# Stages behind an attention, batch by batch: norms and heads of one batch beneath products of the other, weights split within the attention

### What is the reference?

```python
x = x + L0_xattn(layernorm(x), ctx, ctx)   # 16 heads of 32 over one shared key and value head
#   qh = q @ w_q; k, v = split(concat(mem, kv) @ w_kv); softmax(qh k^T / sqrt(32)) v; @ w_concat
x = x + L0_attn(layernorm(x))              # linear attention: qkv = x @ w_qkv + b_qkv
#   q, k = elu(q) + 1, elu(k) + 1; out = q (k^T v) / (q . sum(k) + 1e-8); @ w_proj + b_proj
x = x + L0_ffn(x)                          # 8 experts, the best 2 of softmax, silu(x Wu) * (x Wv) @ Wo
```

### What was edited?

Concat weights: the high part is copied by GpSimd during the first batch's attention, the low part subtracted by VectorE in four rounds of it, and the high part then moved by DMA to where the concat stage reads it. Heads of the first batch: the reciprocal and, for each of four tiles, an addition and a multiplication are put between rounds of the second batch's attention on VectorE; two of these tiles are turned before the last value products. Tiles 6 and 7 of the heads and the low parts of the query/key/value weights are made by GpSimd. The weights and x are reloaded earlier, x in two parts of three and five tiles. Both later norms work by batches: statistics of four tiles, then normalized on ScalarE (scale and bias) in place of VectorE, turned between products of the other batch. In the expert stage an output product comes one half step later in TensorE's order, and the eight comparisons per gate operation become one wide operation. The core of the diff:

```diff
+    sp.wait_ge(s["wc_split"], DC)
+    sp.wait_ge(s["scores_ready"], BATCH_STEPS)
+    load(wc_hi.bitcast(F32), wc_early.bitcast(F32), s["wc_moved"])
+    load_wqkv(0)
+    load(wproj_sb, w_proj.rearrange("(c p) n -> p c n", p=P), s["wproj_loaded"])
+    sp.wait_ge(s["prob_slot_free"], last_whole[0, MIXED] + 1 + NP)
+    load(resid[:, 0:X_FIRST], x_dram[:, 0:X_FIRST], s["x_back0"])
     sp.wait_ge(s["prob_slot_free"], last_whole[B - 1, MIXED] + 1 + NP)
-    for b in range(B):
-        load(resid[:, b * LT:(b + 1) * LT], x_dram[:, b * LT:(b + 1) * LT], s[f"x_loaded{b}"])
-    sp.wait_ge(s["heads_ready"], TT)
-    for i in range(3):
-        load(wqkv_sb[i], w_qkv.rearrange("(c p) n -> p c n", p=P)[:, :, i * D:(i + 1) * D], s["late_loaded"])
-    load(wproj_sb, w_proj.rearrange("(c p) n -> p c n", p=P), s["late_loaded"])
+    load(resid[:, X_FIRST:TT], x_dram[:, X_FIRST:TT], s["x_back1"])
+    sp.wait_ge(s["scores_ready"], ALL_STEPS)
+    load_wqkv(1)
+    load_wqkv(2)
...
+    pool.wait_ge(s["wc_loaded"], 16)
+    pool.wait_ge(s["qparts_loaded1"], 16 * 12)
+    pool.wait_ge(s["box_loaded1"], 32)
+    for c in range(DC):
+        pool.wait_ge(s["prob_slot_free"], NP * (WC_FROM + WC_EVERY * c))
+        nc.gpsimd.tensor_copy(wc_early[:, c], wc_sb[:, c]).then_inc(s["wc_high"], 1)
+    pool.wait_ge(s["late_rec"], 1)
+    for n, t in enumerate(POOL_TILES):
+        us = slice(H, 2 * H)
+        head = heads_of(t)
+        nc.gpsimd.tensor_tensor(head, sums_of(t, slice(0, DH)), sums_of(t, slice(LOW, OC)), ALU.add).then_inc(s["late_sums"], 1)
+        pool.wait_ge(s["late_sums"], n + 1)
+        nc.gpsimd.tensor_tensor(head, head, sum_rec[:, us, t % LT:t % LT + 1].broadcast_to([P, H, DH]), ALU.mult)\
+            .then_inc(s["late_heads"], 1)
+    for part in range(3):
+        pool.wait_ge(s["wqkv_high"], part + 1)
+        nc.gpsimd.tensor_tensor(wqkv_lo[part], wqkv_sb[part], wqkv_hi[part].bitcast(F32), ALU.subtract)\
+            .then_inc(s["wqkv_split"], 1)
...
+    def batch_std(k, b):
+        tiles = slice(b * LT, (b + 1) * LT)
+        act.wait_ge(s["bn_done"], 2 + (k - 1) * B + b)
+        nc.scalar.activation(std[:, tiles], mv[:, tiles, 1], ACT.Sqrt).then_inc(s["std_done"], 1)
+    def normalize_tile(k, t):
+        act.wait_ge(s["middle_ready"], (k - 1) * B + t // LT + 1)
+        nc.scalar.activation(normed[k, t // LT][:, t % LT], resid[:, t], ACT.Identity, bias=middle[:, t:t + 1],
+                             scale=rstd[:, t:t + 1]).then_inc(s["normalized"], 1)
+    def tokens_above(k, b):
+        for c in range(DC):
+            act.wait_ge(s["xT_tp"], turned_before(k, b) + c + 1)
+            nc.scalar.copy(feat_hi[:, c, b * L:(b + 1) * L], psum[:, tokens_banks[k, b][c], :]).then_inc(s["xT_copied"], 1)
...
+    heads_high(0)
+    heads_high(1)
+    copy_sums(B - 1, MIXED - 1)
+    copy_sums(B - 1, MIXED)
+    nc.scalar.activation(warm[:, 0:1], ones[:, 0:1], ACT.Sqrt).then_inc(s["root_table_loaded"], 1)
+    wqkv_above(0)
+    for t in range(2, 5):
+        heads_high(t)
+    wqkv_above(1)
+    heads_high(5)
+    batch_std(1, 0)
+    heads_high(6)
+    normalize_tile(1, 0)
+    normalize_tile(1, 1)
+    heads_high(7)
+    normalize_tile(1, 2)
+    normalize_tile(1, 3)
+    act.wait_ge(s["concat_mm"], LT)
+    wqkv_above(2)
+    tokens_above(1, 0)
+    batch_std(1, 1)
+    for t in range(LT, TT):
+        normalize_tile(1, t)
+    act.wait_ge(s["bias_loaded"], 64)
+    query_exponential(0)
+    query_exponential(1)
+    tokens_above(1, 1)
...
+    linear_high(5)
+    batch_std(2, 0)
+    normalize_tile(2, 0)
+    normalize_tile(2, 1)
+    linear_high(6)
+    normalize_tile(2, 2)
+    normalize_tile(2, 3)
+    linear_high(7)
+    expert_high(3)
+    tokens_above(2, 0)
+    batch_std(2, 1)
+    for t in range(LT, TT):
+        normalize_tile(2, t)
...
+    def batch_statistics(k, b):
+        tiles = slice(b * LT, (b + 1) * LT)
+        for t in range(b * LT, (b + 1) * LT):
+            last = nc.vector.bn_aggr(mv[:, t], bn6[:, t])
+        link(last)
+        nc.vector.tensor_scalar(mv[:, tiles, 1], mv[:, tiles, 1], EPS_LN, None, ALU.add).then_inc(s["bn_done"], 1)
+    def batch_middle(k, b):
+        tiles = slice(b * LT, (b + 1) * LT)
+        dve.wait_ge(s["std_done"], 2 + (k - 1) * B + b)
+        link(nc.vector.reciprocal(rstd[:, tiles], std[:, tiles]))
+        nc.vector.scalar_tensor_tensor(middle[:, tiles], mv[:, tiles, 0], -1.0, rstd[:, tiles], ALU.mult, ALU.mult)\
+            .then_inc(s["middle_ready"], 1)
...
+    def concat_weights_below(c):
+        dve.wait_ge(s["wc_high"], c + 1)
+        low_part(wc_lo[:, c], wc_sb[:, c], wc_early[:, c]).then_inc(s["wc_split"], 1)
+    def reciprocals(b):
+        us = slice(b * H, (b + 1) * H)
+        dve.wait_ge(s["out_slot_free"], 2 + (b + 1) * SPLIT)
+        dve.wait_ge(s["whole_slot_free"], b + 1)
+        return nc.vector.reciprocal(sum_rec[:, us], sums[:, us, :, ONE])
+    def add_sums(t):
+        nc.vector.tensor_tensor(heads_of(t), sums_of(t, slice(0, DH)), sums_of(t, slice(LOW, OC)), ALU.add)\
+            .then_inc(s["sums_done"], 1)
+    def finish_heads(t):
+        us = slice(t // LT * H, (t // LT + 1) * H)
+        dve.wait_ge(s["sums_done"], t + 1)
+        nc.vector.tensor_tensor(heads_of(t), heads_of(t), sum_rec[:, us, t % LT:t % LT + 1].broadcast_to([P, H, DH]),
+                                ALU.mult).then_inc(s["heads_ready"], 1)
+    def beside(b, r):
+        if b == 0:
+            c, at = divmod(r - WC_FROM - 2, WC_EVERY)
+            if at == 0 and 0 <= c < DC:
+                concat_weights_below(c)
+        else:
+            k, at = divmod(r - HEADS_FROM, HEADS_EVERY)
+            if r == HEADS_FROM:
+                link(reciprocals(0))
+            elif at == 0 and 0 < k <= 2 * LT:
+                (add_sums if k % 2 else finish_heads)((k - 1) // 2)
...
         for i in range(ROUNDS - 1):
             low_parts(i * NP + b * BATCH_STEPS, ((1, 2), (3, 2), (5, 2), (7, 2)))
+            beside(b, i)
         low_parts(b * BATCH_STEPS + (ROUNDS - 1) * NP, ((1, 1), (2, 2), (4, 2), (6, 2)))
-    dve.wait_ge(s["wc_high"], 1)
-    low_part(wc_lo, wc_sb, wc_hi).then_inc(s["wc_split"], 1)
...
+    split_heads(0)
+    split_heads(1)
+    reciprocals(1).then_inc(s["late_rec"], 1)
+    dve.wait_ge(s["late_rec"], 1)
+    add_sums(LT)
+    finish_heads(LT)
+    for t in range(TT):
+        if t < TT - 2:
+            split_heads(t + 2)
+        if t == LT:
+            batch_middle(1, 0)
+        add_concat(t)
+        if t % LT == LT - 1:
+            link(statistics(t))
+            batch_statistics(1, t // LT)
+        else:
             statistics(t)
-    layernorm(1, xn2)
-    def split_wqkv(part):
-        dve.wait_ge(s["wqkv_high"], part + 1)
-        low_part(wqkv_lo[part], wqkv_sb[part], wqkv_hi[part]).then_inc(s["wqkv_split"], 1)
-    split_wqkv(0)
-    split_tokens(1, feat_lo, feat_hi)
+        if t == 0:
+            add_sums(LT + 1)
+            finish_heads(LT + 1)
+        if t == TT - 2:
+            tokens_below(1, 0)
+    batch_middle(1, 1)
...
-    flat = lg[:].rearrange("p t e -> p (t e)")
-    for e in range(E):
-        le = lg[:, :, e:e + 1].broadcast_to([P, TT, E])
-        ca = cmpa.rearrange("p (t e) j -> p t e j", e=E)[:, :, e, :]
-        cb = cmpb.rearrange("p (t e) j -> p t e j", e=E)[:, :, e, :]
-        nc.vector.tensor_tensor(ca, lg[:], le, ALU.is_gt)
-        link(nc.vector.tensor_tensor(cb, lg[:], le, ALU.is_equal))
-        link(nc.vector.tensor_tensor(cb, cb, lower[:, e:e + 1, :].broadcast_to([P, TT, E]), ALU.mult))
+
+    others = lg[:].rearrange("p t (o j) -> p t o j", o=1).broadcast_to([P, TT, E, E])
+    own = lg[:].rearrange("p t (e o) -> p t e o", o=1).broadcast_to([P, TT, E, E])
+    ca, cb = (c.rearrange("p (t e) j -> p t e j", e=E) for c in (cmpa, cmpb))
+    nc.vector.tensor_tensor(ca, others, own, ALU.is_gt)
+    link(nc.vector.tensor_tensor(cb, others, own, ALU.is_equal))
+    link(nc.vector.tensor_tensor(cb, cb, lower[:].rearrange("p (o e) j -> p o e j", o=1).broadcast_to([P, TT, E, E]),
+                                 ALU.mult))
     link(nc.vector.tensor_tensor(cmpa, cmpa, cmpb, ALU.add))
...
+        if g == ALL_STEPS - 5:
+            pe.wait_ge(s["exp_done"], ALL_STEPS + 1)
+            turn_heads(0)
+        if g == ALL_STEPS - 3:
+            turn_heads(1)
...
+    for t in range(TT):
+        if t < TT - 2:
+            concat(t)
+            turn_heads(t + 2)
+        if t == TT - 2:
+            concat(t)
+            transpose_tokens(1, 0)
+    concat(TT - 1)
+    pe.wait_ge(s["wqkv_split"], 1)
+    tokens_split(1, 0)
+    for i in range(DC - 1):
+        multiply_queries(i)
+    transpose_tokens(1, 1)
+    multiply_queries(DC - 1)
+    tokens_split(1, 1)
+    for i in range(DC, 2 * DC):
+        multiply_queries(i)
...
+    transpose_tokens(2, 0)
     project(TT - 1)
-    transpose_tokens(2, xn2)
-    pe.wait_ge(s["xT_split"], 4 * DC)
     pe.wait_ge(s["gate_split"], 1)
```

(162 more changed lines are left out.)

105 lines of the change are left out of this document (43 added, 62 removed).

### What did one profiled run look like?

The page is one execution under the profiler, slowest core; times in us unless marked ns, Lnnn a source line. Parts: engine busy times, 40 slices in busy tenths (PEclk is TensorE's granted clock), DMA queues, the critical chain, the costliest instruction groups (busy, mean ns, idle before and its releaser), DMA issues.

```text
span 1534.1 us, 42990 instructions
## 1 busy us (share of the span) xinstructions
PE 1483.5 (97%) x19458; PEld 1004.9 (66%) x19458; DVE 1351.4 (88%) x1096; ACT 1131.8 (74%) x1337; POOL 26.8 (2%) x45
## 2 busy tenths in 40 slices
PE   8999799999999999999999999999999789989998
PEld 6676366666666666666666666666666578866776
DVE  3857999999999999999999999999999877675766
ACT  3455699999999999999999999999999551052111
POOL 1100400000000000000000000000000000000000
PEclk9999899999999999999999999999999899999999
DMA  9747230000000000000000000000000130500001
GB/s 358 276 144 227 57 79 2 3 2 2 2 2 2 2 3 2 2 2 2 2 2 2 3 2 2 2 2 2 2 3 2 62 118 1 147 19 0 1 1 55
DMA packets 38909, 61.49 MB, mean 40 GB/s; under 512 B 3330, under 2 KB 14658, under 8 KB 38466
## 3 DMA queue, kind: packets, MB, share of 16 engines
q1 hardware_dynamic: 38724, 58.71, 11.7%
HBM read 51.27 MB, written 2.10 MB: 35 GB/s over the span
## 4 chain that ended last, share of the span: by engine, by line
PE 90%; DVE 6%; DMA 1%; issue 1%; ACT 1%; SPq 0%; DVEq 0%; ACTq 0%
PE psum L1477 30%; PE psum L1526 29%; PE psum L1272 14%; PE psum L1495 7%; PE psum L1300 3%; PE psum L1313 3%; PE psum L1665 1%; PE psum L1666 1%; PE psum L1667 1%; DVE late_parts L800 1%; DMA resid<-in_x_dram 1%; DMA arena<-in_ctx_dram 1%; DVE arena L789 0%; ACT arena L625 0%; DVE arena L1155 0%
## 5 line engine op out<-in xcount | busy, mean ns | idle before, releaser
L1051 DVE TENSOR_TENSOR arena<-arena 128x2048 bf16<-128x2048 f32 (+1 forms) x456 | 1011.5, 2285 | 15.6 <-ACT arena L625 15.0
L625 ACT ACTIVATE arena<-psum 128x1024 f32<-128x1024 f32 x1024 | 960.7, 1033 | 62.0 <-PE psum L1477 62.0
L1526 PEld LDWEIGHTS psum<-arena 128*128 128x128 bf16 x14560 | 567.2, 98 | 219.3 <-issue 3.4
L1477 PE MATMUL psum<-arena 98*128 98x512 f16 x2048 | 614.8, 381 | 4.8 <-ACT arena L625 3.3
L1526 PE MATMUL psum<-arena 128*128 128x65 f16 x14560 | 594.3, 194 | 2.0 <-DVE arena L1051 2.0
L1272 PE MATMUL psum<-late_parts 128*128 128x512 f32 x864 | 205.1, 394 | 3.7 <-DVE late_parts L800 3.0
L1477 PEld LDWEIGHTS psum<-arena 98*128 98x128 f16 x2048 | 130.8, 98 | 108.1 <-ACT arena L625 102.1
L1272 PEld LDWEIGHTS psum<-late_parts 128*128 128x128 f32 x864 | 162.5, 190 | 38.7 <-DVE late_parts L800 2.5
L1495 PE MATMUL psum<-arena,resid 128*33 128x512 f32 x448 | 118.8, 609 | 0.0
L817 DVE COPY arena<-psum 128x1024 f32<-128x1024 f32 x32 | 39.1, 1223 | 54.4 <-PE psum L1300 54.2
L751 ACT ACTIVATE arena<-psum 128x512 f32<-128x512 f32 x16 | 9.5, 598 | 96.9 <-PE psum L1272 96.9
(11 more groups left out here) (181 smaller groups left out, 660.2 us busy)
## 6 DMA issues: line engine op xcount, KB each, us to landing
arena<-in_ctx_dram SPq DMA_DIRECT2D x32, 1024.0 KB, 7.6
arena<-in_L_attn_w_qkv_dram SPq DMA_DIRECT2D x3, 1024.0 KB, 7.6
resid<-in_x_dram SPq DMA_DIRECT2D x4, 512.0 KB, 9.5
arena<-arena SPq DMA_DIRECT2D x8, 256.0 KB, 4.5
resid<-in_x_dram SPq DMA_DIRECT2D x2, 1024.0 KB, 7.6
arena<-in_L_ffn_Wu_dram SPq DMA_DIRECT2D x8, 256.0 KB, 5.3
arena<-in_L_ffn_Wv_dram SPq DMA_DIRECT2D x8, 256.0 KB, 5.5
arena<-in_L_ffn_Wo_dram SPq DMA_DIRECT2D x2, 1024.0 KB, 8.1
```

Source lines behind the costliest of these rows:

```text
L625: nc.scalar.activation(place_of(g), psum[:, sl:sl + 2, :].rearrange("p a n -> p (a n)"), ACT.Exp, scale=SCALE).then_inc(s["exp_done"], 1)
L1051: nc.vector.tensor_tensor(prob_lo[:, first - 1:first - 1 + size].rearrange("p a n -> p (a n)"), both, hi, ALU.subtract).then_inc(s["lo_rea ...
L1477: last = nc.tensor.matmul(psum[:, 2 * (g % 2) + a, :], kparts[0:3 * DH + 2, first:first + P], qparts[0:3 * DH + 2, b * H + h, :], start=Tr ...
L1526: mm = nc.tensor.matmul(psum[:, 4 + n % 2, t * OC:(t + 1) * OC], lhs, v, start=first and a == 0 and t == 0 and part == 0, stop=False, skip ...
```

### How fast was the old version?

| | |
|---|---|
| measured time, median of 3 | 1536.14 us |
| the profiled execution: its time, span | 1536.17 us, 1534.1 us |
| TensorE busy | 1483.5 us (97%) |
| VectorE busy | 1351.4 us (88%) |
| ScalarE busy | 1131.8 us (74%) |
| GpSimd busy | 26.8 us (2%) |
| chain that ended last: TensorE, VectorE, DMA | 90%, 6%, 1% |
| one 128x512 subtraction of a split (VectorE), one normalized tile (VectorE, mean of eight) | 0.69 us, 0.47 us |
| granted clock, 1210 to 1220 us | 0.50 |
| granted clock, 1375 to 1380 us | 0.50 |

### What was expected?

Behind the attention TensorE sets the time, idle wherever one batch's chain must finish first. Gains of 26 us, less 4 lost in the attention and 1 to 2 for new waits, leave about 21: 1515 us, between 1507 and 1523.

### What happened to the run time?

Change in run time: -1.6%.

The changed kernel takes 1510.97 us (median of four runs, 1510.82 to 1511.73), 24.6 us less than the kernel before (1535.6 in the same runs): ratio 0.9839, 95% interval 0.9822 to 0.9856. The range of the forecast, 1507 to 1523, holds it.

A forecast was written before the change was run, and what follows sets the result against it.

The forecast's parts named there:

- From the fold to the first product: Attention's last fold to first concat product: heads and split weights made earlier give about 9.5 us plus 2.3 of slow clock.
- The first norm: Before the queries: turning one batch beneath products of the other removes about 6 us.
- The second norm and the gate: Before the experts: turning beneath products removes as much as before the queries, about 6 us; later first expert output about 2.
- new waits: In front of the experts: waits for the second batch's norm take another 1 to 2 us.
- slow turning: Before the experts: follows the 4.8 us wait and a split that TensorE waits for; no size of its own.
- gate arithmetic: In front of the first expert output: costs about 4.4 us of TensorE's waits.
- The forecast's term of about 2 us: Expert stage: the later first expert output gives about 2 us.
- The loss in the attention: VectorE within the attention: insertions of 8 us in all, half expected to be absorbed, 4 us lost.
- The strongest rival: Attention: insertions break its rhythm, about 2 us stall at each of thirteen, GpSimd's copies beside; 1541 us; slower: 0.02.

### Why was the forecast right, and which terms were not?

The forecast was 1515 us and the time is 1510.97. The kernel became 24.6 us faster because TensorE no longer stands still behind the attention: turning each batch beneath products of the other is worth 13.4 us (1518.77 us with the turning of both batches put back behind the last product, 1505.4 as changed, both with GpSimd's subtractions held back so that they are not in VectorE's way), and most of the rest is the stretch from the attention's last fold to the first concat product, which shrank from 11.0 to 0.9 us. On the other side 5.6 us were lost in the kernel as changed, because a subtraction on GpSimd held VectorE up. The attention itself gave and cost nothing: its last fold starts at 1207.55 us where it started at 1207.81.

**From the fold to the first product: right.** Forecast were 9.5 us plus 2.3 of slow products; measured 10.1 (the product comes 10.3 us earlier, 0.3 of it from the attention) and 5.13 - 3.01 = 2.1. The distance from the fold's start to the product shows its parts. It was 10.97 us; with the wait for the reloaded x moved, and nothing else, it was 7.75 (the kernel took 1532.67 us); with the changed kernel's heads of the first batch put behind the attention it was 3.30; and it is 0.89 now. So the wait gave 3.2 us and the heads within the attention 2.4. The 4.5 between lie for the most part in when and how the sums are made:

```profile
1209.46 0.55 DVE L1074 RECIPROCAL arena<-arena 128x64 f32<-128x64 f32 x1 [0.38 <-ACT arena L642]
1209.93 2.23 DVE L1075 TENSOR_TENSOR arena<-arena 128x2048 f32<-128x2048 f32 x1
```
```profile
1206.13 0.54 DVE L1198 RECIPROCAL arena<-arena 128x64 f32<-128x64 f32 x1
1206.71 0.69 DVE L1202 TENSOR_TENSOR arena<-arena 128x512 f32<-128x512 f32 x1
```

In the kernel before with the wait moved (first), the first batch's reciprocal waits for the copied sums of both batches and starts 1.53 us behind the fold's start (1207.93), and the sums of the whole batch are added at once; with the heads behind the attention (second) it starts 1.13 us ahead of the fold's (1207.26), and the sums are added tile by tile. The weight split of 2.28 us was not in the way by itself: VectorE stood idle for 0.38 us behind it. No run took these two parts alone.

**The first norm: right.** Forecast were about 6 us. With GpSimd held back the first product of the linear attention's state comes 1322.57 - 1304.00 = 18.6 us earlier than before; less the 10.2 of the first concat product in that run and 2.1 of slow products 6.3 remain. Putting the turning back behind the last product, with GpSimd kept out of VectorE's way, cost 5.3 us there.

**The second norm and the gate: too small.** The forecast took 6 us for the norm, "as much" as the first, 2 for the gate and 1 to 2 back for new waits, 6.5 in all. Measured: 30.2 us of span from the kernel before to the run with GpSimd held back (1534.1 and 1503.9), less the 18.6 up to the first state product, 11.6. The term that was mis-sized is the slow clock: the forecast named the slow turning here, but it put a price to slow products in the first stage only. In the kernel before the second norm's turning was this:

```profile
1374.97 6.32 PE L1262 MATMUL psum<-ident,arena 128*128 128x128 f32 x32 [4.83 <-DVE arena L789]
```

These 32 transposes now take 1.91 + 1.97 = 3.88 us, 2.4 less. And in the kernel before the twelve output products behind the gate's wait of 2.02 us took 4.40 us, from 1410.59 to 1414.99 (mean granted clock 0.66 from 1410 to 1415 us); the same twelve take 2.81 now, from 1387.28 to 1390.09, 1.6 less. Together that is 4.0 of the 5.1 us that were missing. The new waits are 0.72 and 0.18, 0.9 us in place of 1 to 2.

The forecast read 4.4 us of waits in front of the first expert output as gate arithmetic. Only 2.02 of them were, in front of the second group of output products, and 0.17 is left; the other 2.37 stand at the end of the kernel, where the change did nothing. The forecast's term of about 2 us fits the 1.85 that were won. Whether the later output product or the wide comparison won them was not run apart.

**The loss in the attention: wrong.** Four microseconds were expected to be lost, because VectorE showed only 15.6 us of idle time over the attention for about 8 us of insertions, and half of these were taken as lost without a row for it. Nothing was lost: the fold starts 0.3 us earlier than before, and with the heads taken out of the attention again it started another 0.3 us earlier (1207.26), which is within what it varies between runs (1207.02 to 1207.93). The thirteen insertions took 8.6 us; the idle time of VectorE in front of its low parts fell from 15.6 to 9.3 us, and the weight split of 2.28 us at the end is gone. That little idle time was enough, spread over rounds: TensorE waits for VectorE's low parts 0.7 us in the attention now and 2.0 before. The strongest rival, a stall of 2 us at each insertion, did not occur once.

**What was not foreseen: GpSimd beside VectorE.** The forecast treated GpSimd's new work behind the attention as free. Its subtraction of the first weight part (5.02 us) began while VectorE was adding the heads of tile 5; the multiplication behind it, 0.68 us elsewhere, took 4.94 and ended 0.5 us after GpSimd. TensorE waited 3.74 us and then multiplied at a lower clock, 4.57 us in place of 3.01. With GpSimd held back until these heads were done, and nothing else changed, the kernel took 1505.4 us, so this cost 5.6 us. It just about equals what the heads within the attention bring: with them put behind the attention again, and GpSimd's subtraction later by that, the kernel took 1511.03.

So the direction and the main mechanism were right, but that the total came so close was in part luck, because errors offset each other: 4 us that were not lost in the attention and 11.6 - 6.5 = 5.1 more from the second norm and the gate, against 5.6 us lost to GpSimd, make 3.5 of the 3.6 us between the forecast gain of 21 and the measured 24.6.

### What carries over to other kernels?

A stage that must finish a norm before its next product can be opened by splitting it into two halves, and laying the chain of one half beneath the products of the other; price the slow products after each wait as well as the wait, for here they cost 1.6 to 2.4 us more behind waits of 2.0 to 4.8 us. Work handed to an engine that is idle is not free when it touches what the busy one reads: look for operations of one kind whose longest is several times their median (here 0.68 and 4.94 us), and for another engine's operation that ends just ahead of their end. An engine that is 98% busy in a stage (VectorE 577.6 of the 587 us up to 1207 us, before the change) is not full as long as another sets the pace (TensorE 584.5 of them); ask what waits for it, not how busy it is.

### What did the runs show of the hardware?

In these traces a VectorE operation with two inputs in SBUF that began while a GpSimd operation read SBUF ended only when that had ended, or up to its own time later. It shows as busy all the while, not as waiting, so that no wait names GpSimd. It was seen at 128x512 (4.94 us for 0.68, ended 0.54 us after GpSimd; and 1.52 us for the heads of tile 4, beside an addition of 1.65 us) and most plainly at 128x4: 4.40 us for 0.16, begun 0.11 us behind GpSimd and ended 0.02 after it. The Trainium skill, "SBUF — State Buffer", section "Who interferes with whom", says that such a pair contends for one shared read interface and that whichever issues first has it for the whole instruction while the other is blocked. The traces agree, in both orders: an addition that began at 1214.96, 0.10 us ahead of GpSimd, took its usual 0.68 us, and the GpSimd subtraction behind it took 5.02 us where the two later ones took 4.55 and 4.63.

The operation need not have two tensors: an addition of a constant to 128x4 values in SBUF took 1.41 us for 0.17 beside GpSimd and ended with it (1242.44 and 1242.42), and 0.92 us in three other runs. VectorE's operations with one input in PSUM, and its statistics of 128x512 values in SBUF, took their usual 0.67 to 0.75 us during GpSimd's second subtraction of the changed kernel (1220.88 to 1225.43).

After TensorE had stood idle for 3.99 us ahead of a norm's second turning, the sixteen transposes took 3.59 to 3.68 us, at a mean granted clock of 0.50 to 0.53 (0.50 is 1.2 GHz). Where the turning came beneath products, without such a wait, they took 1.91 us at 1.00.
